# Two-layer triangle update: the gate of layer 0's finish as 64-row matmul tiles, and p kept in HBM by block of 32 rows

**Profile.** How to read it: one execution, slowest core, us unless ns; L and a number is a source line. 1 busy time by engine, 2 the same in 40 slices (tenths; PEclk the granted TensorE clock), 3 DMA queues, 4 the chain that set the end, 5 groups by cost and what they waited for, 6 DMA issues and landing times.

```text
span 1079.4 us, 38130 instructions
## 1 busy us (share of the span) xinstructions
PE 982.6 (91%) x15292; PEld 782.4 (72%) x15292; DVE 796.1 (74%) x1272; ACT 679.9 (63%) x1104; POOL 550.2 (51%) x480
## 2 busy tenths in 40 slices
PE   5689997699999999969999995999999999699997
PEld 5533443598888988968999994778878787555554
DVE  6836778776868768679888887756646565589997
ACT  5748775465656666565777763666848576546664
POOL 0002556781651907416777771663909467145553
PEclk9979999799999999989999997999999999899999
DMA  9900000002103021289999920003040220699994
GB/s 347 351 10 1 2 2 2 2 4 98 62 32 129 4 118 42 71 231 251 195 193 211 201 59 1 4 32 129 4 155 6 84 77 20 179 213 274 293 272 155
DMA packets 173205, 121.86 MB, mean 113 GB/s; under 512 B 69764, under 2 KB 152068, under 8 KB 173064
## 3 DMA queue, kind: packets, MB, share of 16 engines
q1 hardware_dynamic: 173064, 119.73, 41.2%
HBM read 69.38 MB, written 50.33 MB: 111 GB/s over the span
## 4 chain that ended last, share of the span: by engine, by line
PE 69%; DVE 12%; issue 9%; DMA 4%; POOL 2%; ACT 2%; SPq 1%; DVEq 1%; POOLq 0%; ACTq 0%
PE PS L505 61%; DVE WK L1411 4%; DMA AB<-x 3%; PE PS L783 3%; PE PS L815 2%; PE PS L592 2%; POOL XT_ALL L1033 1%; POOL AB L360 1%; DMA AB<-k_scratch 1%; PE PS L519 1%; DVE XT_ALL L1462 1%; DVE WK L1415 1%; ACT WK L913 1%; SPq L374 0%; DVE WK L1335 0%
## 5 line engine op out<-in xcount | busy, mean ns | idle before, releaser
L505 PE MATMUL PS<-EFF,XT_ALL 64*128 64x64 f16 (+1 forms) x10368 | 344.9, 201 | 9.0 <-POOL XT_ALL L1033 3.4
L505 PEld LDWEIGHTS PS<-EFF,XT_ALL 64*128 64x128 f16 (+1 forms) x10368 | 317.9, 97 | 41.9 <-issue 15.8
L505 PE MATMUL PS<-AB 64*128 64x128 bf16 (+2 forms) x2058 | 235.0, 281 | 20.6 <-DVE XT_ALL L1300 7.7
L505 PEld LDWEIGHTS PS<-AB 64*128 64x128 bf16 (+2 forms) x2058 | 197.0, 121 | 58.6 <-DVE XT_ALL L1300 14.5
L913 ACT ACTIVATE WK<-PS,T 128x512 f32<-128x512 f32 x256 | 174.4, 685 | 95.8 <-PE PS L505 84.3
L1097 POOL TENSOR_TENSOR AB<-WK,AB 128x512 f32 x128 | 145.2, 1165 | 110.5 <-ACT AB L923 109.7
L360 POOL TENSOR_TENSOR AB<-WK,MS 128x512 f32 x96 | 130.5, 1390 | 106.3 <-DVE WK L1335 106.2
L1033 POOL TENSOR_TENSOR XT_ALL<-AB,XT_ALL 128x512 f16<-128x512 f32 x60 | 70.9, 1187 | 137.7 <-DVE XT_ALL L1300 134.3
L1107 POOL TENSOR_TENSOR WK<-XT_ALL 128x512 f32 (+1 forms) x64 | 73.8, 1156 | 83.7 <-PE PS L768 58.2
L1343 DVE TENSOR_TENSOR WK<-PS,WK 128x512 f32<-128x512 f32 x128 | 85.7, 686 | 32.5 <-ACT WK L913 32.5
L1335 DVE TENSOR_TENSOR WK<-PS,WK 128x512 f32<-128x512 f32 x128 | 86.7, 689 | 30.9 <-ACT WK L913 25.2
(11 more groups left out here) (193 smaller groups left out, 1530.3 us busy)
## 6 DMA issues: line engine op xcount, KB each, us to landing
AB<-x SPq DMA_DIRECT2D x64, 512.0 KB, 7.1
p_scratch<-WK SPq DMA_DIRECT2D x32, 512.0 KB, 2.6
k_scratch<-WK SPq DMA_DIRECT2D x64, 256.0 KB, 2.2
AB<-k_scratch SPq DMA_DIRECT2D x32, 512.0 KB, 10.5
out<-AB SPq DMA_DIRECT2D x16, 1024.0 KB, 9.0
AB<-p_scratch SPq DMA_DIRECT2D x29, 512.0 KB, 7.9
AB<-p_scratch SPq DMA_DIRECT2D x2, 640.0 KB, 5.8
AB<-spread SPq DMA_DIRECT2D x1, 896.0 KB
```

Of the source, the lines that this page charges most:

```text
L505: return nc.tensor.matmul(dst, lhsT, rhs, start=start, stop=stop)
```

**Old kernel.**

| what | value |
|---|---|
| median of three runs | 1078.99 us (1077.98 to 1082.49) |
| profiled execution | 1081.22 us, span 1079.4 us |
| TensorE busy in the span | 982.6 us (91%) |
| VectorE busy | 796.1 us (74%) |
| ScalarE busy | 679.9 us (63%) |
| GpSimd busy | 550.2 us (51%) |
| DMA | 121.86 MB in 173205 packets, 69764 of them under 512 B |
| stage of layer 0's finish | about 482 to 655 us of the span |

**Computes.**

```python
def layer0(z):                       # z = group_norm(x)
    zn = ln(z)
    a = mask * sigmoid(zn @ w_ag + b_ag) * (zn @ w_ap + b_ap)
    b = mask * sigmoid(zn @ w_bg + b_bg) * (zn @ w_bp + b_bp)
    p = einsum('bikc,bjkc->bijc', a, b)
    return (ln(p) @ w_z + b_z) * sigmoid(zn @ w_g + b_g)

def layer1(z):                       # z = group_norm(x)
    zn = sparse_norm(z)
    a = sigmoid(lin(zn, W_ga, b_ga)) * lin(zn, W_la, b_la)
    b = sigmoid(lin(zn, W_gb, b_gb)) * lin(zn, W_lb, b_lb)
    k = einsum('bitc,bjtc->bijc', a, b)
    return sigmoid(lin(zn, W_go, b_go)) * lin(sparse_norm(k), W_lo, b_lo)

x = x + layer0(group_norm(x))
x = x + layer1(group_norm(x))
```

**Modification.** From group 4 on, the gate of layer 0 is computed with 64-row tiles. The row half q of the activations meets the diagonal block q of the weights, and writes 64 columns per row of the picture into the first half of bank q, so that a group takes half of banks 0 and 1 where it took the whole of one of them in turn. TensorE therefore waits for the sigmoid of the group before (it waited for the one before that). ScalarE's sigmoid reads both halves and writes the same tile in the same order.

`p_scratch` is laid out with the block of 32 rows ahead of the channels. Storing a pair of channels becomes two DMAs of 256-byte runs (16 for each partition), where one DMA wrote 4 KB per partition. A block is loaded in four DMAs with 4 KB for each partition, where it was read in 256-byte runs. The same bytes are moved.

```diff
-    p_dram = nc.dram_tensor("p_scratch", [P, CH // 2, 2 * ROWS * 2], f32, kind="Internal").ap()
+    p_dram = nc.dram_tensor("p_scratch", [P, NB, CH // 2, 2, 2 * BR], f32, kind="Internal").ap()
     k_dram = nc.dram_tensor("k_scratch", [CH, ROWS, 2, P], f32, kind="Internal").ap()
-    p_blocks = p_dram.rearrange("p c (q r e) -> p (c q) (r e)", q=2, e=2)
+    p_blocks = p_dram.rearrange("p b c q n -> p b (c q) n")
...
-                    sp.dma_start(p_dram[:, ds(at_pair, 1), :],
-                                 st[:, pair % 2].rearrange("p n e -> p (n e)").unsqueeze(1)
-                                 ).then_inc(p_stored[pair % 2], 16)
+                    tile = st[:, pair % 2].rearrange("p n e -> p (n e)").rearrange("p (q b n) -> p q b n", q=2, b=NB)
+                    for q2 in range(2):
+                        sp.dma_start(p_dram[:, :, ds(at_pair, 1), q2, :], tile[:, q2].unsqueeze(2)
+                                     ).then_inc(p_stored[pair % 2], 16)
...
-                def load_p(row, s):
+                def load_p(block, s):
 
                     for h in range(4):
-                        sp.dma_start(ptb[:, s, h * CH // 4:(h + 1) * CH // 4, :],
-                                     p_blocks[:, h * CH // 4:(h + 1) * CH // 4, ds(row * 2, 2 * BR)]
+                        piece = slice(h * CH // 4, (h + 1) * CH // 4)
+                        sp.dma_start(ptb[:, s, piece, :].rearrange("p c n -> p (c n)").unsqueeze(1),
+                                     p_blocks[:, ds(block, 1), piece, :].rearrange("p b c n -> p b (c n)")
                                      ).then_inc(p_in[s], 16)
...
                         for s in range(2):
-                            sp.wait_ge(p_stored[s], 16 * stored)
+                            sp.wait_ge(p_stored[s], 32 * stored)
 
                         sp.wait_ge(ein_done, CH - CHUNK + hi // 8 + 1)
-                        sp.dma_start(ptb[:, 0, lo:hi, :], p_blocks[:, lo:hi, 0:2 * BR]).then_inc(p_in[0], 16)
+                        sp.dma_start(ptb[:, 0, lo:hi, :], p_blocks[:, 0, lo:hi, :]).then_inc(p_in[0], 16)
...
                 def project_gate(g):
-                    if layer == 0:
+                    if layer == 0 and g < AHEAD:
                         for r in range(GR):
-                            last = rows_times(PS[:, g if g < AHEAD else g % 2, :], g, r, E_G)
+                            last = rows_times(PS[:, g, :], g, r, E_G)
+                        last.then_inc(g_done, 1)
+                    elif layer == 0:
+                        for r in range(GR):
+                            hi, lo = (half(g, i)[:, r * P:(r + 1) * P] for i in range(2))
+                            for i, (x, w) in enumerate(((hi, w_hi), (hi, w_lo), (lo, w_hi))):
+                                for q in range(2):
+                                    rows = slice(q * CH, (q + 1) * CH)
+                                    last = mm(PS[:, q, r * CH:(r + 1) * CH], x[rows, :],
+                                              w[rows, E_G + q * CH:E_G + (q + 1) * CH], i == 0, i == 2)
                         last.then_inc(g_done, 1)
...
                     if AHEAD <= g < NG:
 
-                        pe.wait_ge(sg_done, g - 1)
+                        pe.wait_ge(sg_done, g)
                         project_gate(g)
...
-                            nc.scalar.activation(sg[k % 4], PS[:, k if ahead else k % 2, :], ACT.Sigmoid,
-                                                 scale=T[:, 22:23]).then_inc(sg_done, 1)
+                            if ahead:
+                                nc.scalar.activation(sg[k % 4], PS[:, k, :], ACT.Sigmoid,
+                                                     scale=T[:, 22:23]).then_inc(sg_done, 1)
+                            else:
+                                nc.scalar.activation(sg[k % 4].rearrange("p (r q c) -> p r q c", r=GR, q=2),
+                                                     PS[:, 0:2, 0:GR * CH].rearrange("p q (r c) -> p r q c", r=GR),
+                                                     ACT.Sigmoid, scale=T[:, 22:23]).then_inc(sg_done, 1)
```

More of the change, by code:

```diff
@@ L468, in _ @@
                         for s in range(2):
-                            sp.wait_ge(p_stored[s], 16 * stored)
+                            sp.wait_ge(p_stored[s], 32 * stored)
                         sp.wait_ge(ein_done, CH - CHUNK + hi // 8 + 1)
-                        sp.dma_start(ptb[:, 0, lo:hi, :], p_blocks[:, lo:hi, 0:2 * BR]).then_inc(p_in[0], 16)
+                        sp.dma_start(ptb[:, 0, lo:hi, :], p_blocks[:, 0, lo:hi, :]).then_inc(p_in[0], 16)
                 for s in range(2):
-                    sp.wait_ge(p_stored[s], 16 * (CH // 4))
-                sp.dma_start(ptb[:, 0, 56:CH, :], p_blocks[:, 56:CH, 0:2 * BR]).then_inc(p_in[0], 16)
+                    sp.wait_ge(p_stored[s], 32 * (CH // 4))
+                sp.dma_start(ptb[:, 0, 56:CH, :], p_blocks[:, 0, 56:CH, :]).then_inc(p_in[0], 16)
                 load_rows(0, 0)
                 load_rows(HR, 1)
-                load_p(BR, 1)
+                load_p(1, 1)
                 load_rows(2 * HR, 2)
@@ L486, in _ @@
                             row = sp.snap(b2 * (2 * BR) + (slot * HR + HS * HR))
-                            p_row = sp.snap(b2 * (2 * BR) + (s * BR + 2 * BR))
+                            p_block = sp.snap(b2 * 2 + (s + 2))
                             groups = sp.snap(b2 * (2 * BG) + ((slot + 1) * HG))
@@ L495, in _ @@
                                 sp.wait_ge(tb_done, tiles)
-                                load_p(p_row, s)
+                                load_p(p_block, s)
                 sp.wait_ge(xadd_done, NG)
@@ L945, in chunk @@
                             if c % 2 == 0:
-                                reached(act, p_stored[s], q * (16 * CHUNK // 4) + 16 * (c // 4))
+                                reached(act, p_stored[s], q * (32 * CHUNK // 4) + 32 * (c // 4))
                                 reached(act, acc_done, q * CHUNK + max(c - 2, 0))
@@ L992, in _ @@
                 for s in range(2):
-                    act.wait_ge(p_stored[s], 16 * (CH // 4))
+                    act.wait_ge(p_stored[s], 32 * (CH // 4))
                 def finish_steps(g0, n_steps, lo):
```

**After the run.** The edit hardly moved the run time (-0.41%).

The changed kernel takes 1076.95 us (median of 20 runs, 1074.20 to 1080.12); the kernel before, run beside it, takes 1081.25 us (20 runs, 1077.98 to 1084.74). The ratio is 0.9959, with a 95% interval of 0.9950 to 0.9969: faster by 4.3 us, or 0.4%. The profiled execution has a span of 1075.2 us, where it was 1079.4.

A forecast was written before the change was run, and what follows sets the result against it. TensorE was taken to set the pace in layer 0's finish, VectorE next. From 1079 us, 55 groups at 2.45 us save 11 and the stores cost 1: 1079 - 11 + 1 = 1069 us, range 1061 to 1077.

The forecast's parts named there:

- A gain within 0.5%: Whole kernel: the outcome that its time stays within 0.5% of the kernel before; chance 0.15.
- The step that failed: Layer 0's finish: the gate's 24 small matmuls take 0.36 us instead of 0.67, TensorE's group about 2.34 us.
- VectorE and the handoffs: Layer 0's finish: with both engines near 2.35 us, handoffs make a group 2.4 to 2.5 us; 2.45 used.
- the finish: Layer 0's last stage, 510 to 655 us: 55 groups at 2.45 us instead of 2.65 save 11 us.
- The stores: Stores of p in 256-byte runs: 512 KB lands in about 4.9 us instead of 2.6, costing perhaps 1 us.
- The right rate: Gate in layer 0's finish: 15 ns per small matmul, two running at a time, read from the projections.
- VectorE as the next limit: Layer 0's finish: VectorE comes next after TensorE, 26.61 us busy in 30, 2.35 us per group.
- The loads in 4 KB runs: Loads of p in layer 0's finish: room for the DMA engines at 0.90 to 1.03, no saving by themselves.
- The way to slower: Stores land in 7.9 us, ScalarE waits 2.7 us 16 times, 1111 us in all; slower had chance 0.08.

**Why the direction was right and the size wrong.**

The forecast was 1069 us from 1079, a gain of 10; the gain was 4.3 us (ratio 0.9959, interval 0.9950 to 0.9969), less than half of it. A gain within 0.5% had been given a chance of 0.15. The time, 1076.95 us, lies at the edge of the range of 1061 to 1077, beside a kernel before that took 1081.25 and not 1079.

- **The step that failed: what the 64-row gate costs TensorE.** The forecast took the gate's block as 24 matmuls of 15 ns, 0.36 us in place of 0.67, and so a TensorE group of 2.34 us. The gate cost 0.56 us, and TensorE's group came out at 2.54 us. The rate itself was right: with the gate issued twice, 24 more tiles added 0.35 us, 14.6 ns each. What was left out is the change between full-array and 64-row tiles. Going in cost 0.09 us and coming out 0.11, together 0.21 us of the 0.31 us that the tiles save. **This is the main cause of the small gain:** in some 55 groups TensorE spends 11.6 us on it. A run that added no work, and its control, show it. Cut in two lots around the full-array bias matmul, the same 24 tiles made a group 0.31 us longer (2.85 us) and the kernel 15.9 us slower than the changed one. The same cut in the full-array gate cost 0.06 us per group.
- **Where the gain went.** The forecast let VectorE and the handoffs hold a group at 2.45 us; the change of shape put TensorE at 2.54. That is 0.09 us in each of some 55 groups, 5 us: the finish gained 5.9 us where 11 were forecast. The stores took 1.5 us by the traces instead of 1.
- **The right rate came by luck.** It was read from the projections, where units of 48 small tiles alternate with full-array ones. The forecast spread 984 matmuls in 30.18 us over about 30 units, 1.0 us each, and so gave a split unit 0.7 us. The 984 are 14 split and 13 full units. Counted so, a split unit takes 0.91 us, which is 48 tiles at 14.6 ns and 0.21 us for the way in and out. The miscount removed just the term that the forecast then lacked; with the right count the small matmuls would have come out at 19 ns, and the price of the change of shape was there to be found in the kernel before.
- **A page's rule for it.** The Trainium skill, TensorEngine Tiling (Array Packing), section Key Properties, says that changing the tiling mode drains TensorE. The traces agree in this: the first 64-row weights load after 0.17 us of idle time, where full-array weights load under the matmul ahead of them. How much of the 0.21 us is the emptying of the array and how much the weight load that is no longer hidden wasn't separated.
- **VectorE as the next limit was sized rightly but never reached.** The forecast let VectorE and the handoffs take a group from 2.34 to between 2.4 and 2.5 us. With half of the full-array gate matmuls left out TensorE's work is 2.31 us, and the group took 2.40 on average, with VectorE busy for 29.63 of 30 us; that kernel was 15.9 us faster than the one with its gate whole. In the changed kernel TensorE is busy for 30.00 of 30 and VectorE for 27.57. By that run, had the tiles cost what was forecast, the stage would have come close to the forecast.
- **The loads in 4 KB runs gave nothing by themselves, as forecast.** They brought the DMA share from 0.90 to 0.60, but with the new gate on the old layout the group is the same 2.54 us with the DMA engines at 0.90 to 1.01. A queue that is full is not a bottleneck as long as every block lands before its group.
- **The stores in 256-byte runs cost a little more than was forecast.** The new layout alone made the kernel 1.6 us slower (ratio 1.0015, interval 1.0005 to 1.0024), where about 1 was forecast. Most of the cost sits at the end of the einsum, where the last stores stand in the chain: the last load of p is issued at 479.58 us instead of 477.43, and in the changed kernel the finish starts 1.0 us later after the last einsum began. The other 0.5 us is in the three chunks ahead. The way to slower, stores that land in 7.9 us, did not come: the halves land in 3.3 us, against 2.6 us for a whole pair in 4 KB runs. ScalarE waited for a store three times, 4.8 us in all, and not 2.7 us sixteen times.
- **The parts add up.** The gate alone gave 6.4 us by its ratio (interval 0.9919 to 0.9963), the layout alone took 1.6; together 4.8, against 4.4 by the ratio of the whole change. By these ratios the gate alone would have been the better change, though its interval overlaps that of the whole.

**What to carry to other kernels.**

A price per matmul that is read as the average of a stage is only as good as the count behind it, and the average hides what each change of shape costs. Check the count against the numbers of each shape. Before a lot of row tiles is put between full-array matmuls, count the changes of shape: here each way cost about 0.1 us, so a lot of 24 f16 tiles saved 0.11 us instead of 0.31, and a lot of 12 loses against six full-array matmuls (0.28 us and the way in, against 0.33). One long lot for several groups, or neighbours of the same shape, would pay the way in and out less often; no run here tried that. And a layout that relieves busy DMA engines is worth nothing until something waits for them, while its dearer stores may end in a chain elsewhere.

**What the runs showed of the hardware.**

- 64-row f16 tiles of 64 columns pass TensorE at 14.6 ns each at a granted clock of 1.00 (2.4 GHz). A full-array matmul of 128 columns takes 0.67/12 us, 56 ns; half the columns would be 28 ns, so two of the tiles pass at a time.
- A change from full-array to 64-row matmuls costs 0.09 to 0.11 us, and the way back 0.10 to 0.11 us. It shows in the trace as idle time of the weight loads that is put down to issue (0.17 us, and 0.23 us behind a matmul of 512 columns), while the matmul engine looks fully busy, since its ends are modelled. A TensorE whose matmul row is 30.00 of 30 us busy may still be losing 0.2 us in every 2.5. The row of the weight loads shows it: 27.10 of 30 us, where it was 29.57.
- The first f32 weights cost 0.06 us more when they follow a short f16 matmul than when they load under one of 512 columns (0.95 and 0.89 us for the eight matmuls with w_z).
